# Both heads' transposes ahead of the product with V in steps 1 to 4 of a pair, and no separate semaphore increments behind waits

### What is the reference?

```python
q = jnp.einsum('qdh,bcd->bhcq', Q, x) * sq
k = jnp.einsum('qdh,bcd->bhcq', K, x) * sq
v = jnp.einsum('vdh,bcd->bhcv', V, x) * sv
att = jnp.einsum('bhcq,bhCq->bhcC', q, k) / d_query
att = jnp.where(causal, att, -jnp.inf)
p = jax.nn.softmax(att, axis=-1)
y = jnp.einsum('bhcC,bhCv->bhcv', p, v)
z = jnp.einsum('dvh,bhcv->bcd', W, y) * (math.sqrt(d_embed / d_value) / num_heads)
```

### Which lines change?

In steps 1 to 4 of a pair (`GT` is 4) the transposes of head 1 stand directly behind those of head 0, and the product with V comes after both. In steps 5 to 7, and in step 0, which ends the pair before, the product with V still stands between the two heads' transposes. The helper `apart`, its semaphore and all its calls, on VectorE, ScalarE and GpSimd, are taken out; the waits in front of them stay.

```diff
-        kept_apart = sem("kept_apart")
...
-        def apart(eng):
-
-            eng.sem_inc(kept_apart, 1)
-
         def rstd_of_batch(pool, phase, b):
...
             pool.wait_ge(stats_ready, n + 1)
-            apart(pool)
             pool.tensor_tensor(rstd[:, cols], meanvar[:, cols, 1], eps[:, :], ALU.add).then_inc(var_ready, 1)
...
                     act.wait_ge(a["pv"], ONE + TB * n + GT * half + GT)
-                    apart(act)
                     act.activation(yT[:, ds(p, 1), half * GW:(half + 1) * GW].rearrange("p o t -> p (o t)"), bank(6),
...
                         elif step:
                             turn_probs(n, step - 1, 0, prev)
+                            if step <= GT:
+                                turn_probs(n, step - 1, 1, prev)
                             if step >= 2:
                                 values_of(n, parity, step - 2)
                             elif prev:
                                 values_of(n - 1, 1 - parity, TB - 1)
-                            turn_probs(n, step - 1, 1, prev)
+                            if step > GT:
+                                turn_probs(n, step - 1, 1, prev)
...
                     elif prev:
                         dve.wait_ge(a["pT"], turned(n - 1, step + TB - 2, hh, 1))
-                    apart(dve)
                     dve.tensor_tensor_reduce(out=probs[:, 2 * (step % 2) + hh, 0:w],
...
```

### What does the profiler show before the change?

How to read it: one execution, slowest core, us unless ns; L and a number is a source line. 1 busy time by engine, 2 the same in 40 slices (tenths; PEclk the granted TensorE clock), 3 DMA queues, 4 the chain that set the end, 5 groups by cost and what they waited for, 6 DMA issues and landing times.

```text
span 2013.4 us, 36339 instructions
## 1 busy us (share of the span) xinstructions
PE 1819.3 (90%) x13137; PEld 1104.8 (55%) x13137; DVE 1286.5 (64%) x3168; ACT 1074.7 (53%) x2212; POOL 280.4 (14%) x341
## 2 busy tenths in 40 slices
PE   5888752699999899999999999899999999999976
PEld 3555531122222266666766666676666676667664
DVE  5777787333433455556577677567767757677768
ACT  2333321588888566566366566445656536566621
POOL 2444513100000001011111001120010120001110
PEclk8999965799999899999999999999999999999996
DMA  3000059978998100101000100101001010010100
GB/s 113 1 1 1 1 101 143 146 88 105 113 114 98 34 16 16 30 16 30 16 16 16 27 20 16 26 16 31 16 16 30 16 26 16 18 28 16 30 12 21
DMA packets 79198, 80.41 MB, mean 40 GB/s; under 512 B 5945, under 2 KB 59709, under 8 KB 78894
## 3 DMA queue, kind: packets, MB, share of 16 engines
q1 hardware_dynamic: 79021, 78.09, 24.3%
HBM read 70.06 MB, written 7.60 MB: 39 GB/s over the span
## 4 chain that ended last, share of the span: by engine, by line
PE 72%; issue 11%; DVE 7%; POOL 4%; ACT 3%; DMA 2%; SPq 1%; POOLq 0%; DVEq 0%; PEldq 0%; ACTq 0%
PE banks L1417 16%; PE banks L1377 16%; PE banks L1393 14%; PE banks L1342 6%; PE banks L1252 5%; PE banks L1261 4%; PE banks L1345 3%; PE banks L1530 3%; ACT arena L946 2%; DMA parts_dram<-arena 2%; PE banks L1284 1%; POOL arena L779 1%; PE banks L1500 1%; PE banks L1489 1%; PE banks L1485 1%
## 5 line engine op out<-in xcount | busy, mean ns | idle before, releaser
L1792 DVE CUSTOM_DVE_ANT_0 arena<-banks,mod_rows 128x640 f32<-128x640 f32 (+7 forms) x512 | 368.6, 755 | 136.5 <-PE banks L1377 120.8
L990 ACT ACTIVATE arena<-arena 128x640 f32<-128x640 f32 (+7 forms) x512 | 392.5, 770 | 64.5 <-DVE arena L1792 60.7
L1417 PE MATMUL banks<-const,arena 128*128 128x128 f32 x2304 | 363.7, 285 | 1.8 <-DVE arena L539 0.5
L1377 PE MATMUL banks<-arena 64*128 64x512 f32 (+3 forms) x1536 | 338.6, 519 | 5.8 <-DVE arena L1792 5.1
L1417 PEld LDWEIGHTS banks<-const,arena 128*128 128x128 f32 x2304 | 246.3, 141 | 158.4 <-issue 149.8
L537 ACT ACTIVATE arena<-banks 128x512 f32<-128x512 f32 (+3 forms) x384 | 174.5, 489 | 276.5 <-PE banks L1417 276.5
L1393 PE MATMUL banks<-arena 128*64 128x128 f32 x4608 | 309.2, 279 | 1.8 <-DVE arena L539 1.5
L946 ACT ACTIVATE arena<-banks 128x1024 f32<-128x1024 f32 x256 | 248.1, 1021 | 48.8 <-PE banks L1252 47.6
L1393 PEld LDWEIGHTS banks<-arena 128*64 128x64 f32 x4608 | 247.4, 137 | 43.7 <-issue 40.8
L539 DVE COPY arena<-banks 128x512 f32<-128x512 f32 (+3 forms) x384 | 201.8, 553 | 103.6 <-PE banks L1417 99.8
L806 POOL TENSOR_TENSOR arena<-arena,mod_rows 128x256 f32<-128x256 f32 x128 | 90.2, 738 | 1061.0 <-issue 672.1
(11 more groups left out here) (199 smaller groups left out, 2009.1 us busy)
## 6 DMA issues: line engine op xcount, KB each, us to landing
arena<-wT_dram SPq DMA_DIRECT2D x128, 256.0 KB, 18.8
mod_rows<-inv_dram SPq DMA_DIRECT2D x64, 256.0 KB, 4.3
arena<-in_qkv SPq DMA_DIRECT2D x34, 192.0 KB, 4.2
arena<-parts_dram SPq DMA_DIRECT2D x48, 128.0 KB, 5.8
parts_dram<-arena SPq DMA_DIRECT2D x8, 384.0 KB, 9.4
x<-in_x SPq DMA_DIRECT2D x4, 512.0 KB, 9.0
wT_dram<-arena SPq DMA_DIRECT2D x8, 256.0 KB, 5.4
arena<-in_r_const SPq DMA_DIRECT2D x1, 1536.0 KB, 6.8
```

The costliest lines, as they stand in the source:

```text
L990: act.activation(row, row, ACT.Exp, bias=neg_max[:, u:u + 1], scale=-1.0, accum_out=denom[:, parity, u:u + 1]).then_inc(a["exp"], 1)
L1377: last = pe.matmul(bank(2 * hh + at // GW)[:, 0:w], q_pair[head, parity, i * P:(i + 1) * P], k_pair[head, parity, at:at + w], start=True, ...
L1417: last = pe.transpose(bank(turn_bank(i, hh, q))[:, kk % GT * P:(kk % GT + 1) * P], probs[:, 2 * (i % 2) + hh, kk * P:(kk + 1) * P], ident)
L1792: dve.tensor_tensor_reduce(out=probs[:, 2 * (step % 2) + hh, 0:w], in0=banks[:, 2 * hh:2 * hh + 2, :].rearrange("p n t -> p (n t)")[:, 0:w ...
```

### What were the times without the change?

| | before |
|---|---|
| time, median of 3 runs | 2015.61 us (2013.37 to 2015.62) |
| the profiled execution: time, span | 2015.48 us, 2013.4 us |
| TensorE busy | 1819.3 us (90%) |
| VectorE busy | 1286.5 us (64%) |
| ScalarE busy | 1074.7 us (53%) |
| GpSimd busy | 280.4 us (14%) |
| instructions | 36339 |

### What was expected?

TensorE was taken to set attention's pace, busy 737.45 of 750.00 us, with losses between matmul groups and where VectorE holds up scores. Borders 10.9 us plus 3 us from increments elsewhere gave -14 us: 2002 us, range 1992 to 2012.

### What happened to the run time?

Faster: a run takes 0.73% less time than it did.

| | before | after |
|---|---|---|
| time, median of four runs each | 2014.49 us (2012.25 to 2015.62) | 1998.97 us (1995.97 to 2000.66) |
| ratio, 95% interval | | 0.9927 (0.9913 to 0.9942) |
| span of the profiled execution | 2013.4 us | 1996.5 us |
| start of the first scores | 701.17 us | 701.65 us |
| first scores to the last step's scores | 1216.92 us | 1200.11 us |

The kernel is 0.7% faster. In the profiled executions 16.8 of the 16.9 us came in the attention stage, which the last two rows span (they are the first and the last start of the scores' line in the timeline). The first line is from the page of the kernel before, the others are from that of the kernel after. The lines are renumbered: the transposes are now L1404, the scores L1364, the product with V L1380, the masked maximum L1778, the copy of head 1's transposes L528.

What follows compares the result with a forecast made beforehand.

Steps and rivals of the forecast that it cites:

- Four borders become three in steps 3 and 4: TensorE in attention: one 0.17 us weight-load gap fewer in each of two steps, 0.34 us a pair, 10.9 us over 32 pairs.
- Steps 1 and 2 hold none of it: Attention's first two steps after step 0: projections or feed-forward tiles behind the product with V keep the borders at four.
- VectorE keeps up, through the increments: VectorE, step 3's scores to step 4's: saving about 0.17 us ahead of each step's maximum, it keeps up with 0.34 us.
- 3 us from the increments elsewhere: Outside those attention steps, above all in retention: removed increments estimated to save 3 us, without rows for it.
- the 14 us: Whole kernel: predicted saving, summed from 10.9 us of borders and 3 us of increments; chance of faster 0.80.
- The second exponential does not hold up head 1's transposes: Step 3: it ends at 1229.85 us, ahead of head 0's transposes at 1230.33 us, so moving head 1's forward costs no wait.
- The slower outcome, 2037 us: Steps 3 and 4: product with V did hide the exponential or copy; 64 x 0.33 = 21 us lost; chance of slower 0.07.
- the copy that frees the bank: Steps 3 and 4: possibly hidden by the product with V; half a microsecond lost, less 0.17 us, if so.

### Why was the prediction right?

The forecast was 2002 us, 14 us faster, in a range of 1992 to 2012 us; the kernel went from 2014.49 to 1998.97 us, a ratio of 0.9927 (0.9913 to 0.9942). The main cause is that two losses which covered each other went together: in steps 3 and 4 of a pair TensorE lost one border, a change between two shapes of matmuls that idles its weight loads for 0.17 us, and VectorE, whose masked maxima release the next scores, lost 0.18 us from the semaphore increment ahead of each of two maxima and 0.14 us of waiting for head 1's transposes. With the reorder alone the kernel took 2012.05 us, with the increments taken out alone 2006.28 us, with both 1998.97 us. In a pair with a feed-forward tile steps 3 to 5 shrank by 0.15, 0.19 and 0.51 us in these three. Summed over all 32 pairs of the profiled executions, steps 3 and 4 gave 11.0 us, where the forecast had 10.9; step 5 gave 4.5 us, steps 1 and 2 took back 2.2 us, and step 6 gave 3.3 us by a fall of the clock that the execution after did not have.

Point by point:

- **Four borders become three in steps 3 and 4, 0.34 us a pair: right in kind and nearly in size.** Step 3 went from 2.60 to 2.45 us and step 4 from 3.36 to 3.18. Steps 1 and 2 hold none of it, as forecast, but are not free: with the reorder left out of them they were 0.04 and 0.05 us shorter than with it, so that a pair of the first batch netted 0.24 us instead of 0.34. In step 2 the projection, now right behind a border, takes 2.05 instead of 1.95 us, which the count of borders had left out. The forecast put 0.17 us at every border; from the scores to the transposes the loads idled for 0.12 to 0.76 us, but that border stands in both kernels and drops out of the difference.
- **VectorE keeps up, through the increments: right that it must, too small in size, and half the reason was missing.** The forecast had 0.17 us ahead of each of two maxima (its rows gave 0.22 - 0.03 = 0.19; it measured 0.18), enough to keep the 0.34 us. The increments alone did not give this: VectorE's copy of head 1's transposes then waited 0.24 us for them, because the product with V still stood ahead. The reorder removed that wait, so the way from step 3's scores to step 4's first maximum shrank by 0.50 us (from 5.00 to 4.50 us), and in a pair with a feed-forward tile step 5, whose second head waits for step 4's second maximum, gained 0.18 us more (4.58 to 4.40). Such a pair thus gained 0.42 us in all; the 18 of them that are neither first nor last in a batch make 7.6 us.
- **3 us from the increments elsewhere, an estimate without rows: far too large.** The first scores started at 701.17 us before and 701.65 after, so ahead of attention nothing was won. With the increment taken out ahead of the masked maximum only, and all others left in, every step of the pairs was as with the whole change, within 0.01 us. Only behind the last step's scores is something left: 95.3 us in each of three profiles with the other increments, 94.3 to 94.8 us in the three without.
- **That the measured gain came so near the 14 us is in part luck.** Step 5's gain, which it did not hold, stands against the loss in steps 1 and 2 and the 3 us that mostly did not come. In the profiles there is also a fall of TensorE's clock at the end of the second batch, which cost 3.2 us in the execution before and did not come in the one after; without it they differ by 13.7 us (16.9 - 3.2). How much of the 15.5 us between the timed medians is due to such falls is not shown.
- **The second exponential does not hold up head 1's transposes: right.** In step 3 it ended at 1225.67 us, the group that reads it started at 1226.02 us. The slower outcome, 2037 us, had rested on that wait or on the copy that frees the bank; neither appeared: the eight transposes of step 4 ran as one group.

### What carries over to other kernels?

Where TensorE changes between matrix shapes, count the borders per step and put groups of one shape side by side. Where the group that is moved out of the way only comes to stand ahead of another group of that shape, as the product with V did ahead of the projections in steps 1 and 2, the count stays and nothing is gained. Before counting the saving, follow the engine that releases the next group: a saving on one of two coupled engines is given back as a wait, and here two edits worth 0.14% and 0.39% alone were worth 0.73% together. An instruction between a wait and the operation that it guards, even a bare semaphore increment, cost 0.18 us here where that operation was what the next engine waited for; inside the pairs the others of this kernel showed no cost.

### What did the runs show of the hardware?

- A change of shape on TensorE left its weight loads idle: from the product with V (128\*64) to the transposes (128\*128) for 0.17 us at 179 of 180 places between 1000 and 1890 us of the kernel before, from the transposes to the projections, which keep the shape, for nothing at all 59. From the transposes to the product with V it was mostly 0.16 to 0.17 us, and from the scores (64\*128) to the transposes, behind long matmuls, 0.12 to 0.76 us in the kernel after. Waits on semaphores that were already met left no gap inside a group of six or eight transposes.
- With a semaphore increment between its wait and itself, VectorE's masked maximum started 0.22 us after the end of the operation that it waited for; without it, 0.04 us. The Trainium skill, Perfetto Trace Analysis, section DVE / Act Engine Instruction, says that an instruction is pushed into a wait queue, where it waits for its semaphores, and that the sequencer is then ready to decode the next; that fits, but no run here shows where the wait was held.
- The fall of TensorE's clock came in four of six profiles, always at the end of the second or third batch, behind waits of 1.30 to 1.94 us; behind others of up to 1.36 us, and one of 1.80 us, it did not come. The granted clock of the slow stretches was 0.59 to 0.65 on average, of the same stretch without a fall 1.00, and a fall cost 3.2 us each time. The Trainium skill, TensorE: Matmul & The Clock Gate, section The HAM clock gate, names two levels, 2.4 and 1.2 GHz; the product with V in step 6 took 2.40 us in the slow stretch and 1.31 us at the higher level, which fits.
